# Order of work inside the three convolution stages of a graph network: TensorE, VectorE and GpSimd

### Which function is being tuned?

```python
def _gcn_conv(x, src, dst, deg_isqrt, W, b, n):
    h = x @ W
    norm = deg_isqrt[src] * deg_isqrt[dst]
    msgs = h[src] * norm[:, None]
    out = jax.ops.segment_sum(msgs, dst, num_segments=n)
    return out + b
def _pairnorm_pn(x):
    norm = jnp.sqrt(jnp.sum(x * x, axis=1, keepdims=True)) + EPS
    return x / norm
...
prev = x
for W, b in ((W1, b1), (W2, b2)):            # stages CV1 and CV2
    x = _gcn_conv(x, src, dst, deg_isqrt, W, b, n)
    x = _pairnorm_pn(x)
    x = x + prev
    prev = x
    x = jax.nn.gelu(x, approximate=False)
return _gcn_conv(x, src, dst, deg_isqrt, W3, b3, n)   # stage CV3
```

### Which lines change?

TensorE's step in the three convolutions becomes sums, transposes, products; it was sums, products, transposes. On GpSimd, in CV1 and CV2, the power of a block is called ahead of the index copy and the gathers of a step instead of behind them; it is the power of the same block as before (`k.back(LEAD).back(4)` and `k.back(LEAD + 4)` are one block). On VectorE, in CV1 and CV2, the reciprocal and the residual come directly behind the epsilon; `unscale_own` (CV1) and `finish` come after them.

```diff
@@ GpSimd, dense
                 def step(k):
+                    if ph in (CV1, CV2) and k.back(LEAD + 4).exists():
+                        power(ph, k.back(LEAD + 4))
                     fetch(ph, k)
                     j = k.back(LEAD)
                     if ph == L0:
                         if j.back(4).exists() or j.back(6).exists():
                             power(ph, j)
-                    elif j.back(4).exists():
+                    elif ph in (L2, CV3) and j.back(4).exists():
                         power(ph, j.back(4))
@@ TensorE, dense
                     if k.exists():
                         sum_edges(ph, k)
+                    if ph in (CV1, CV2, CV3) and k.back(1).exists():
+                        turn(ph, k.back(1))
                     if k.back(2).exists():
                         multiply(ph, k.back(2))
                     if ph == L0 and k.back(8).exists():
                         column_sums(k.back(8))
-                    if k.back(1).exists():
+                    if ph in (L0, L2) and k.back(1).exists():
                         turn(ph, k.back(1))
@@ VectorE, dense_gelu
                     if k.back(5).exists():
                         norm_eps(ph, k.back(5))
+                    if k.back(5).exists():
+                        norm_inv(ph, k.back(5))
+                        residual_scaled(ph, k.back(5))
                     if ph == CV1 and k.exists():
                         unscale_own(k)
-                    if k.back(5).exists():
-                        norm_inv(ph, k.back(5))
                     if k.back(7).exists():
                         finish(ph, k.back(7))
-                    if k.back(5).exists():
-                        residual_scaled(ph, k.back(5))
```

### What did one profiled run look like?

The page is one execution under the profiler, slowest core; times in us unless marked ns, Lnnn a source line. Parts: engine busy times, 40 slices in busy tenths (PEclk is TensorE's granted clock), DMA queues, the critical chain, the costliest instruction groups (busy, mean ns, idle before and its releaser), DMA issues.

```text
span 4242.9 us, 101987 instructions
## 1 busy us (share of the span) xinstructions
PE 3315.4 (78%) x21790; PEld 2641.4 (62%) x21790; DVE 3794.9 (89%) x15635; ACT 2491.6 (59%) x8018; POOL 2826.4 (67%) x2918
## 2 busy tenths in 40 slices
PE   7569579999798888888884999966775777667765
PEld 2234279999655555555553888856665777566665
DVE  8988879999599999999996999868887799899999
ACT  8669557777465555555553555556665777633332
POOL 4000067777488888888875667678887888665654
PEclk9889889999899999999997999979897999898888
DMA  9300145555322222222213666567776899777775
GB/s 362 148 1 0 13 141 166 168 166 167 101 70 86 81 78 81 84 78 81 84 48 98 195 197 197 175 188 245 239 236 210 263 297 294 243 236 219 224 217 173
DMA packets 368988, 673.61 MB, mean 159 GB/s; under 512 B 66028, under 2 KB 70118, under 8 KB 368754
## 3 DMA queue, kind: packets, MB, share of 16 engines
q1 hardware_dynamic: 329746, 593.07, 42.8%
q0 software_dynamic: 39008, 78.21, 7.5%
HBM read 438.49 MB, written 232.57 MB: 158 GB/s over the span
## 4 chain that ended last, share of the span: by engine, by line
DVE 32%; PE 28%; issue 16%; POOL 14%; ACT 4%; DMA 3%; DVEq 2%; POOLq 0%; SPq 0%; ACTq 0%
POOL rows_in L647 7%; DVE arena L1576 6%; POOL pow_out L668 6%; DVE bn L1487 5%; PE bank L871 4%; PE bank L869 4%; ACT arena L1057 3%; PE bank L749 3%; DVE nb L1508 2%; PE bank L851 2%; PE bank L848 2%; PE bank L843 2%; DVE arena L1694 2%; DVE arena L1479 2%; DVE mv L1494 2%
## 5 line engine op out<-in xcount | busy, mean ns | idle before, releaser
L668 POOL TENSOR_TENSOR pow_out<-pow_in,powers 128x4 f32<-128x4 f32 (+1 forms) x592 | 858.4, 1450 | 541.2 <-DVE pow_in L1503 495.6
L647 POOL DMA_INDIRECT rows_in<-y,idx_now x588 | 637.6, 1084 | 143.5 <-issue 108.4
L1048 ACT ACTIVATE arena<-bank,scale_all 128x128 f32<-128x128 f32 x1960 | 560.3, 371 | 284.3 <-PE bank L832 279.2
L832 PE MATMUL bank<-rows_in,arena 128*128 128x128 f32 x3920 | 572.4, 293 | 141.2 <-DMA rows_in<-y,idx_now 107.4
L832 PEld LDWEIGHTS bank<-rows_in,arena 128*128 128x128 f32 x3920 | 518.2, 206 | 170.6 <-issue 168.9
L1057 ACT COPY arena<-bank 128x512 f32<-128x512 f32 x490 | 293.4, 599 | 368.6 <-PE bank L851 368.0
L1576 DVE TENSOR_SCALAR arena<-arena,pow_out,nb 128x128 f32<-128x128 f32 x1176 | 485.2, 478 | 0.1
L871 PE MATMUL bank<-straight,arena 128*128 128x128 f32 x3136 | 482.3, 284 | 0.0
L647 POOL DMA_INDIRECT rows_in<-x,idx_now x392 | 407.0, 1038 | 97.2 <-issue 94.4
L1487 DVE BATCH_NORM_STATS2 bn<-arena 128x6 f32<-128x128 f32 x1960 | 422.9, 276 | 40.3 <-ACT arena L1077 39.5
L871 PEld LDWEIGHTS bank<-straight,arena 128*128 128x128 f32 x3136 | 451.2, 201 | 11.7
(11 more groups left out here) (306 smaller groups left out, 8962.8 us busy)
## 6 DMA issues: line engine op xcount, KB each, us to landing
arena<-y SPq DMA_DIRECT2D x388, 256.0 KB
arena<-spill_even SPq DMA_DIRECT2D x294, 256.0 KB
arena<-spill_odd SPq DMA_DIRECT2D x294, 256.0 KB
y<-arena SPq DMA_DIRECT2D x291, 256.0 KB
x<-arena SPq DMA_DIRECT2D x194, 256.0 KB
arena<-x SPq DMA_DIRECT2D x194, 256.0 KB
spill_even<-arena SPq DMA_DIRECT2D x1, 25344.0 KB, 71.6
spill_odd<-arena SPq DMA_DIRECT2D x1, 25344.0 KB, 138.2
```

Source lines behind the costliest of these rows:

```text
L647: pool.indirect_dma_start(rows_in[:, k.slot, t, :], None, SOURCE[ph], bass.IndirectOffsetOnAxis(ap=idx_now[:, k.slot, t:t + 1], axis=0)).t ...
L668: pool.tensor_tensor(pow_out[:, j.slot, lo:hi], pow_in[:, j.slot, lo:hi], exponents[:, lo:hi], ALU.pow).then_inc(stage["powered"], 1)
L832: last = nc.tensor.matmul(sub(sum_bank(ph, k), a), hot_of(k, a // 2)[:, a % 2 * P:(a % 2 + 1) * P], rows_in[:, k.slot, a // 2, :], start=T ...
L1048: last = nc.scalar.activation(sub(u[:, k.s3, :], a), sub(sum_bank(ph, k), a), ACT.Copy, scale=scale_col(SCALE[ph][0], k, a))
```

### How fast was the old version?

| | |
|---|---|
| time, median of 3 runs | 4242.94 us (4240.16 to 4245.75) |
| the profiled execution: its time, its span | 4244.7 us, 4242.9 us |
| VectorE (DVE) busy | 3794.9 us, 89% |
| TensorE (PE) busy | 3315.4 us, 78% |
| GpSimd (POOL) busy | 2826.4 us, 67% |
| ScalarE (ACT) busy | 2491.6 us, 59% |
| chain that ended last, by engine | DVE 32%, PE 28%, issue 16%, POOL 14% |
| mean granted TensorE clock | 0.924 of full speed |

### What was predicted before the run?

The prediction took GpSimd, its power lengthened by VectorE's match, to set CV1's pace; 98 x 0.7, about 69 us less, with at most a few us from CV2 and zero from TensorE's order, gave 4174 us, range 4135 to 4236.

### What happened to the run time?

Change in run time: -0.63%.

The kernel after takes 4215.45 us (median of 4 runs, 4214.36 to 4216.14) against 4241.55 us before, measured beside it: ratio 0.9937, 95% interval 0.992 to 0.9954. That is 26 us less. 69 us less had been forecast.

A forecast was written before the change was run, and what follows sets the result against it.

The forecast's parts named there:

- The main cause: CV1: GpSimd's power and VectorE's match hinder each other in a lock; power 2.17 us beside the match, 1.04 without.
- Which part does it: CV1: GpSimd's power coming two gathers earlier makes VectorE's match fall beside the gathers, giving VectorE's own pace of 4.13 us.
- CV1 goes from 5.0 to 4.3 us a block, about 69 us less: CV1: VectorE's 4.13 us pace plus 0.17 us replaces 5.0 us a block; 98 x 0.7, about 69 us less.
- 0.17 us for epsilon, reciprocal and residual in direct succession: CV1, VectorE: these now follow each other without other work between; cost allowed is one small instruction, 0.17 us a block.
- CV2 already has the short power, and gains at most a few us: CV2: power already takes 1.04 us and a block 4.0 us; gain at most a few us.
- TensorE's order: TensorE's new order frees nothing on the path; VectorE is busy throughout CV3, so zero is counted there.
- The rival named in the prediction: Power put onto the match in CV2, CV1 unchanged: 0.7 us for each of 98 blocks, about 4310 us; slower 0.11.

### Why was the prediction right in kind and wrong in size?

The kernel takes 26 us less because in CV1 a GpSimd instruction and VectorE's work no longer collide in nearly every block (34.7 us less there), and not the forecast 69 us less, because CV1's 5.0 us a block did not hold at the ends of the stage, because the new order makes VectorE's own chain longer, and because it makes GpSimd issue gathers later in CV2.

**The main cause, right.** The prediction said that in CV1 GpSimd's power (one instruction of 1.04 us a block) and VectorE's one-hot match (0.60 us) hinder each other. In the kernel before, the power met this work in most blocks of CV1 and took about 2.17 us instead of 1.04, and VectorE waited for it at the epsilon: 62 powers of over 1.8 us, 50.5 us of waits from 2800 to 3200 us. After the change there is one such power and no such wait, and CV1's powers span 427.4 us instead of 462.1. That the meeting with VectorE's work was the cause is shown by a kernel with none of the change in which only the match was moved behind the reciprocal: CV1 397.1 us, and 4169.49 us in all, ratio 0.9825. Too narrow was that it is the match: in all 62 cases `add_own` (VectorE's addition of a block's own rows, 1.13 us) was running when the power began, with the match directly behind it, and with the match moved eight powers in CV2 still took 2.04 to 2.05 us beside `add_own` alone. How much each of the two holds the power was not tried. The length of a power does not come from its data, which are the same in all these kernels.

**Which part does it, only half right.** The prediction gave it to GpSimd's order, which calls the power two gathers earlier. GpSimd's part alone does free CV1 (407.2 us, 4214.65 us in all). But VectorE's part alone does so too (425.5 us, 4193.70 us in all): with its longer chain VectorE takes 4.51 us a block and never waits for a power, and the power comes to lie beside the residual, away from `add_own` and the match. That the longer chain is what moved it there is read from the trace and was not tried by itself. Within the whole change GpSimd's part adds nothing in CV1: with GpSimd's old order put back CV1 takes 426.3 us, with the new one 427.4.

**The term that was mis-sized: "CV1 goes from 5.0 to 4.3 us a block, about 69 us less".** It measured 34.7 us, and both ends of it were off.
- The start: 5.0 us was read from one stretch of 200 us. It holds for the middle of the stage (4.96 us from the sixth power to the 91st) and not for its ends: the first five steps, before the meetings begin, take 4.35 us each, and the last seven 2.65. Over the whole stage the kernel before takes 462.1 us for 97 steps, 4.76 us each. At 98 blocks that is 23 us of the forecast that was never there.
- The end: 427.4 / 97 = 4.41 us instead of 4.30. The prediction allowed 0.17 us for epsilon, reciprocal and residual in direct succession. They cost about 0.37 us in a steady block (4.50 from match to match, 4.13 before), most of it in two gaps: the reciprocal starts 0.04 us behind the end of the epsilon and the residual 0.13 us behind the end of the reciprocal, where independent instructions start 0.07 to 0.08 us before the end of the one in front. With VectorE's order put back CV1 takes 406.2 us, 21.2 us less than with the whole change.

**"CV2 already has the short power, and gains at most a few us": failed.** CV2 took 388.2 us instead of 381.4, a loss no larger than two profiles of kernels of equal time differ by (381.4 and 374.9 us); but with GpSimd's old order put back CV2 takes 368.4 us, and the kernel 4193.71 us instead of 4215.45 (ratios 0.9879 and 0.9937, with intervals that lie apart). The price of calling the power first is that GpSimd works in order. If the squares are not ready, the gathers of the step wait behind the power. The timeline of CV2 after shows one such round (L647 a gather, L834 TensorE's sum of gathered rows):

```profile
3409.04 1.06 POOL L647 DMA_INDIRECT rows_in<-y,idx_now  x1 [0.30 <-issue]
...
3411.54 1.38 PE L834 MATMUL bank<-rows_in,arena 128*128 128x128 f32 x8 [2.59 <-DMA rows_in<-y,idx_now]
...
3412.92 0.96 POOL L647 DMA_INDIRECT rows_in<-y,idx_now  x1 [0.31 <-issue]
...
3415.35 1.19 POOL L668 TENSOR_TENSOR pow_out<-pow_in,powers 128x4 f32<-128x4 f32 x1 [1.46 <-ACT junk_sq L1074]
...
3416.86 1.03 POOL L647 DMA_INDIRECT rows_in<-y,idx_now  x1 [0.17 <-issue]
```

TensorE waits 2.59 us for rows of a gather, and ScalarE's squares come the later for it; GpSimd stands 1.46 us in front of the power, and the next gather goes out at 3416.86, 2.98 us after the end of the one before it. In CV2 GpSimd waits 31 times for the squares, 19.9 us in all, against 3 times and 4.2 us with its old order. That GpSimd's order costs the 20 us is shown by the run; that it does so by this loop is read from the waits and was not tried by itself. A second loss of like size stands beside it: in the whole change 53 of CV2's 98 powers take 1.1 to 1.8 us, with `add_own` and the match beside them, against 4 with GpSimd's old order, and together the powers take 117.3 us against 103.4. The waits (15.7 us more) and the longer powers (13.9 us more) add up to more than the 19.8 us of the stage; how the loss divides between them is not shown.

**TensorE's order, right.** It was counted at zero; alone it measured a ratio of 0.9987 (0.9974 to 1.0001).

In sum: CV1 -34.7, CV2 +6.8, CV3 +2.1 us make -25.8 us; the two profiled executions differ by 28.6 us (the rest lies between the stages) and the medians by 26.1. The rival named in the prediction, the power put onto the match in CV2, happened only in small (a mean of 1.24 us instead of 1.04 from 3400 to 3600 us).

### What carries over to other kernels?

- When two engines of nearly equal pace wait for each other once per block and also hinder each other, look at when their instructions meet before counting their work: moving one 0.6 us call behind the wait earned 1.75% here, more than the whole three-part change.
- Where an engine works in order and also issues transfers, call an instruction that may have to wait after the transfers, not ahead of them (ahead of them it cost about 20 us here), unless its result is what somebody waits for. Put unrelated work between two small dependent instructions (0.37 us a block here).
- Take the time per block of a stage from its whole length, not from a stretch in its middle: the first and last blocks cost less (4.76 us against 5.0 here).

### What did the runs show of the hardware that was not expected?

The power does not become slower in proportion to what VectorE does beside it; it is held. In the kernel before, 70 powers of CV1 and CV2 took over 1.5 us. All of them ended 1.50 to 1.52 us after the start of the match beside them, 0.90 to 0.91 us after its end, whether it began 0.53 us in (2.04 us long), 0.66 us in (2.17 us) or 0.86 us in (2.37 us). The match itself kept its 0.60 us. It matters at which point of the power VectorE's work falls: a match that began 0.34 us into the power in the kernel with GpSimd's part alone did nothing to it (1.05 us), one that began 0.55 us into it doubled it (2.11 us), and in the kernel before one that began 0.69 us into it left 1.33 us.

What VectorE does when the power begins tells more than the match. In CV1 and CV2 of the eight kernels 200 powers took over 1.5 us. In 199 of them an instruction of `add_own` was running 0.08 us after the power's start, and 17 of the 200 had no match beside them at all. Where the residual was running at that moment (636 powers) or the match (57), none took over 1.5 us. It is not enough that `add_own` runs: 327 powers with it there stayed under 1.5 us, 221 of them under 1.1. What the power does at those moments the profile does not show.

The Trainium skill, page "SBUF — State Buffer", section "Who interferes with whom", says that VectorE and GpSimd share a pair of ports that one instruction holds exclusively, that the first to start gets it, and that VectorE needs it in its two-port modes or, against a GpSimd instruction that reads SBUF, with two inputs in SBUF. The trace agrees that the power is held and not slowed in proportion, and that what runs at the start of a held power is an instruction with two tensors in SBUF: `add_own` had begun 0.39 us ahead of the power at 3108.01 us. It differs in that neither need be held: in the kernel with the match moved, a power that began 0.10 us ahead of `add_own` kept its 1.04 us (3001.05 us) and `add_own` its 1.13 us.
